# Node rows fetched for 128 partitions, and two small tables read from PSUM, in a seven-pass graph network

**Profiler page.** One profiled execution on the slowest core, in us unless ns is written; L12 is line 12 of the kernel. 1 busy time (PEld: TensorE's weight loads), 2 busy tenths in 40 slices (PEclk: granted clock), 3 DMA queues, 4 the chain that ended last, 5 costly groups with the idle time before them and its releaser, 6 DMA issues.

```text
span 8368.5 us, 68014 instructions
## 1 busy us (share of the span) xinstructions
PE 3184.3 (38%) x15108; PEld 1686.2 (20%) x15108; DVE 5602.6 (67%) x10686; ACT 2322.6 (28%) x6710; POOL 5450.6 (65%) x5372
## 2 busy tenths in 40 slices
PE   3677656666600000110000020000036777667777
PEld 1333333333300000000000010000023444334433
DVE  5666656666477777657777758888875555455554
ACT  1000000000245555435555534555530000000000
POOL 4777767777466666546666646666646666676666
PEclk9777777777755555555555555555557888778887
DMA  2222222222244444334444434444422222222222
GB/s 79 94 97 95 93 80 97 96 95 95 83 137 139 142 140 142 117 120 140 143 142 141 136 108 138 141 140 143 142 62 94 96 94 95 83 91 96 96 94 87
DMA packets 371897, 929.28 MB, mean 111 GB/s; under 512 B 107787, under 2 KB 140629, under 8 KB 371751
## 3 DMA queue, kind: packets, MB, share of 16 engines
q0 software_dynamic: 220208, 517.27, 21.8%
q1 hardware_dynamic: 151543, 410.66, 12.9%
HBM read 520.70 MB, written 406.64 MB: 111 GB/s over the span
## 4 chain that ended last, share of the span: by engine, by line
DVE 21%; issue 20%; another core or an unknown queue 19%; POOL 18%; PE 16%; ACT 3%; DMA 2%; SPq 1%; DVEq 0%; ACTq 0%; POOLq 0%
POOL arena L1653 18%; PE banks_ps L1393 6%; DVE outs L656 4%; DVE work L789 3%; PE cin_ps L1393 3%; DVE work L672 3%; PE cout_ps L1393 2%; DVE pair_ps L749 2%; DVE bias L672 1%; DVE pair_ps L746 1%; PE banks_ps L1357 1%; DVE work L785 1%; DVE UA L751 1%; DVE arena L682 1%
## 5 line engine op out<-in xcount | busy, mean ns | idle before, releaser
L1653 POOL DMA_INDIRECT arena<-table,near_idx x5002 | 5060.9, 1012 | 2263.2 <-issue 1494.7
L1393 PE MATMUL banks_ps<-arena,work 125*128 125x384 bf16 x6750 | 1486.1, 369 | 539.7 <-issue 431.6
L1370 PE MATMUL cin_ps<-ident,tails 128*128 128x128 f32 x9 | 2.7, 439 | 3658.4 <-DVE tails L911 3658.4
L1143 ACT ACTIVATE arena<-banks_ps,tile_base 125x128 bf16<-125x128 f32 x432 | 158.9, 368 | 3506.9 <-remote 2414.6
L1393 PEld LDWEIGHTS banks_ps<-arena,work 125*128 125x128 bf16 x6750 | 697.1, 106 | 1245.3 <-issue 847.7
L672 DVE TENSOR_TENSOR work<-arena 125x640 bf16<-125x640 bf16 x1890 | 914.1, 484 | 40.6 <-ACT arena L1143 33.9
L789 DVE TENSOR_TENSOR_SCAN work<-banks_ps,work 128x1024 f32<-128x1024 f32 x336 | 769.6, 2291 | 11.5
L1370 PEld LDWEIGHTS cin_ps<-ident,tails 128*128 128x128 f32 x9 | 1.5, 212 | 3659.6 <-DVE tails L911 3659.6
L746 DVE COPY_PREDICATED pair_ps<-near_late,pair_ps 128x896 f32<-128x896 uint8 x336 | 368.4, 1097 | 527.9 <-remote 311.8
L656 DVE SCALAR_TENSOR_TENSOR outs<-outs,same,arena 128x128 f32<-128x128 f32 x1568 | 543.9, 347 | 219.6 <-DMA arena<-table,near_idx 173.4
L656 DVE SCALAR_TENSOR_TENSOR outs<-outs,fence,arena 128x128 f32<-128x128 f32 x1568 | 545.2, 348 | 118.0 <-DMA arena<-table,near_idx 81.2
(11 more groups left out here) (243 smaller groups left out, 5140.6 us busy)
## 6 DMA issues: line engine op xcount, KB each, us to landing
rows_plain<-outs SPq DMA_DIRECT2D x448, 448.0 KB
rows_att<-outs SPq DMA_DIRECT2D x336, 504.0 KB
arena<-table,near_idx POOLq DMA_INDIRECT x5002
table<-arena SPq DMA_DIRECT2D x18, 500.0 KB
qtable<-arena SPq DMA_DIRECT2D x33, 250.0 KB
table<-H SPq DMA_DIRECT2D x24, 250.0 KB
arena<-qtable,near_idx POOLq DMA_INDIRECT x168
arena<-rows_plain,last_i POOLq DMA_INDIRECT x100, 3.3
```

Source lines behind the costliest of these rows:

```text
L1393: ins = pe.matmul(pick_bank[u], hot_src[k][u][:, t, :], parts3[:, :, t, :], start=(t == 0), stop=(t == NB - 1))
L1653: pool.indirect_dma_start(dst, None, tab, bass.IndirectOffsetOnAxis(ap=idx, axis=0))\
```

**Starting point.**

- time, median of 3 (lowest to highest): 8386.17 us (8375.25 to 8396.43)
- profiled execution, its time / its span: 8370.12 us / 8368.5 us
- VectorE busy: 5602.6 us (67%)
- GpSimd busy: 5450.6 us (65%)
- PE busy (weight loads beside it): 3184.3 us (38%) (1686.2 us)
- ScalarE busy: 2322.6 us (28%)
- edge gathers of the ring (L1653, table): 5002, minimum 942, median 949, longest 5085 ns
- node row fetches after sum and max passes: 100, median 1203 ns
- node row fetches after attention passes: 75, median 1203 ns
- degree comparisons L708, 64 and 49 wide: 112 each, mean 619 and 511 ns
- bias multiply L724: 112, mean 959 ns

**Reference program.**

```python
def sage_conv(x, src, dst, Wl, b, Wr):            # passes 0, 1: sum / degree
    agg = segment_sum(x[src], dst)
    deg = segment_sum(ones(E), dst)
    return (agg / maximum(deg, 1.0)[:, None]) @ Wl + b + x @ Wr

def transformer_conv(x, src, dst, ...):           # passes 2, 3; pass 4 adds edge_bias[edge_type]
    alpha = sum(q[dst] * k[src], -1) * SCALE
    a = exp(alpha - segment_max(alpha, dst)[dst])
    a = a / segment_sum(a, dst)[dst]
    return segment_sum(v[src] * a[:, :, None], dst) + x @ sw + sb

def gin_layer(h, src, dst, W, b):                 # passes 5, 6: max
    agg = segment_max(h[src], dst)
    agg = where(isfinite(agg), agg, 0)
    return (h + agg) @ W + b
```

**Change tried.** The node row fetch covers all 128 partitions: `last_rows` spans the whole arena in its partitions, the index tile is cleared at the start, so that partitions 125 to 127 fetch row 0, and the readers still take the first 125 partitions. The number table and the edge bias table are copied once each into columns of a PSUM tensor that the first two passes leave free; the degree comparison, the type comparison and the bias multiply read them there. The bias table is laid out in its copy with the types innermost, in the order in which the multiply reads it.

```diff
-        last_rows = arena[0:NP, 0:NB * AW]
+        last_rows = arena[:, 0:NB * AW]
 ...
         def node_rows(k):
             w = AW if KINDS[k] == ATT else D
+            return last_rows[0:NP, 0:NB * w].rearrange("p (i f) -> p i f", f=w)
+
+        def all_rows(k):
+            w = AW if KINDS[k] == ATT else D
             return last_rows[:, 0:NB * w].rearrange("p (i f) -> p i f", f=w)
 ...
+        iota_ps = flag_ps[:, 384:384 + LO]
+        ebias_ps = flag_ps[:, 448:448 + HEADS * TYPES].rearrange("p (h k) -> p h k", k=TYPES)
 ...
+            step(v.memset(last_i[:, :], 0))
 ...
             step(v.tensor_copy(lo_iota[:, :], lo_iota_i[:, :]))
+            v.wait_ge(s_far, 1)
+            step(v.tensor_copy(iota_ps, lo_iota[:, :]))
 ...  hots
-                                lo_iota[:, 0:width].unsqueeze(1).to_broadcast([P, GROUP, width]),
+                                iota_ps[:, 0:width].unsqueeze(1).to_broadcast([P, GROUP, width]),
                                 ALU.is_equal).then_inc(s_hot, 1)
 ...  edge_bias
-                                    lo_iota[:, 0:TYPES].unsqueeze(1).to_broadcast([P, GROUP, TYPES]),
+                                    iota_ps[:, 0:TYPES].unsqueeze(1).to_broadcast([P, GROUP, TYPES]),
                                     ALU.is_equal).then_inc(s_bias, 1)
 ...
-                                    ebias[:, :, :].rearrange("p k h -> p h k").unsqueeze(1).to_broadcast(
-                                        [P, GROUP, HEADS, TYPES]), ALU.mult).then_inc(s_bias, 1)
+                                    ebias_ps.unsqueeze(1).to_broadcast([P, GROUP, HEADS, TYPES]),
+                                    ALU.mult).then_inc(s_bias, 1)
 ...  prepare_weights
                 v.wait_ge(s_weights, 16 * N_WEIGHTS)
+                step(v.tensor_copy(ebias_ps, ebias[:, :, :].rearrange("p k h -> p h k")))
 ...  fetch_nodes
-                        fetch(node_rows(k)[:, i, :], rows[KINDS[k]], last_i[0:NP, i:i + 1], s_node[b])
+                        fetch(all_rows(k)[:, i, :], rows[KINDS[k]], last_i[:, i:i + 1], s_node[b])
```

**Effect.** Run time stayed within half a per cent, up by 0.48%.

The changed kernel takes 8434.88 us (median of 11 runs, 8421.71 to 8466.44) against 8396.56 us before (11 runs, 8375.25 to 8419.97): ratio 1.0048, 95% interval 1.0032 to 1.0065. It is 0.5% slower, where 0.9% faster was forecast.

What follows compares the result with a forecast made beforehand. The prediction took GpSimd, issuing one gather after another, to bound most of the four sum and max passes. Terms of 32 + 15 + 30 us, less 2 for a wait and copies, gave 75 us saved: 8311 us, between 8245 and 8365.

Steps and rivals of the forecast that it cites:

- The first term: Node fetches after the passes: 128 instead of 125 partitions saves 39 us of GpSimd time, 32 us counted as gain.
- The second term: Sum passes: tables in PSUM stop SBUF contention, gathers fall by 27 and 50 us, 15 and 30 us counted.
- The third term: Bias multiply: contiguous table instead of strided, 959 ns toward 619, frees 38 us of VectorE hidden behind GpSimd; no gain.
- The rival that was named: Picking passes: shifted rhythm lowers TensorE's granted clock, some thirty exposed picks cost 114 us, ending at 8425 us; slower given 0.04.

**Why the prediction was wrong.**

**What happened.** The kernel got 0.48% slower because of the faster node fetch. While 128-partition fetches were issued back to back, one every 1.25 us (1.50 before), semaphore updates, mostly those by which PE releases ScalarE, came through up to some 12 us late, the latest only after the last fetch. PE then stood idle (11.41 us in the stage after pass 0) and worked longer at 1.2 GHz. The seven stages behind the passes (from the first node fetch to the next pass's first gather) took 618.5 us and not 576.5. With the 128-partition fetch alone the kernel took 8535.44 us against 8501.12 (ratio 1.0046), the whole loss; with the tables alone in PSUM it took 8498.61 (0.9999); and with 0.14 us or more put between the fetches of the whole change it took 8389.51 against 8387.35 (1.0002).

The forecast was 75 us faster, the result is 38 us slower. By these ratios the node fetch, forecast to gain 32 us, lost some 39, and the tables, forecast to gain 43 with the cost of their copies, gained about 1, which is within the noise.

**The first term, 32 us gained on the node fetches, is the step that failed most.** The size at the engine was right: 944 ns and not 1203, 25 fetches in 31.2 us and not 37.4, 45 us in all stages (39 forecast; the fetches after attention passes take 944 ns too, not the 1022 assumed). Putting nearly all of it on the path was the error. VectorE's waits for node rows were read as waits of the path, but in the stage after pass 0 the work behind VectorE was the slower one: before the change a block of four node tiles took PE 7.59 us at 1.2 GHz, while four fetches took 6.0. A faster supply could win little there beyond its first block, which reached VectorE 6.3 us after the first fetch and not 7.8. With a wait put after every four fetches, the fetches of the stage after pass 2 took 57.4 us and not 37.7, and the stage was no longer (100.8 us against 102.3). The forecast had noticed that PE and ScalarE pace some attention stages and had not looked at the clock of PE just there: 0.50 of full speed, 1.2 GHz, in the windows from 1110 to 1145 us, PE having stood idle for 14.83 us before its first matmul of the stage. And it had no term for what the faster issuing would do to the updates of other engines.

What the term is worth without that side effect stays open. With that pause in the whole change, which keeps the updates in time, the stages are 7.5 us shorter than before (569.0 against 576.5, one profile each) and the kernel is no faster. With the 128-partition fetch alone and the same pause, the tables left in SBUF, the kernel took 8468.68 us against 8501.12, a gain of the size that was forecast; but its one profile is of an execution some 50 us slower than that median and doesn't show where the gain comes from. Single stages vary without any late update: the one after pass 1 took from 108.5 to 137.4 us in the profiles that have none.

**The second term, 45 us from undisturbed gathers, was right at the engine and worth nothing at the end.** GpSimd's gathers fell from 724.5 to 703.5 us in pass 0 and from 753.5 to 690.6 in pass 1 (forecast: 27 and 50 us less), and the passes, up to the first node fetch, took 1033.5 and 1024.8 us against 1030.7 and 1021.8. The forecast had counted 45 of its 77 us as gain, as GpSimd looked 91 and 95% occupied, and had kept back the rest because the picks through PE could bind next. Nothing was left as gain, and the waits point that way: GpSimd also waits for the indices that ScalarE stages, ScalarE waits for PE's transposes of the picks, and those releases come late too. GpSimd's wait for indices grew by 75.5 us in pass 1 (45.1 to 120.6). An engine can be occupied at 95% in the mean and still sit in a loop that others close. The traces show where the time went; that these waits set the length of the pass is argued, as no run took them away.

The Trainium skill, SBUF — State Buffer, section Who interferes with whom, says that a VectorE operation with two SBUF inputs contends with a GpSimd operation that reads SBUF, and that one with a single SBUF input doesn't, outside VectorE's two-port modes. The traces agree: with one input in PSUM the mean gather of pass 1 went from 1.107 to 1.024 us. The same section says that PE and ScalarE never wait on anyone for SBUF; what held them up here is no such port by that rule, and the runs don't show what it is.

**The third term was right.** The bias multiply fell from 959 to 614 ns (the 619 ns of the degree comparison were forecast), and that it brings nothing by itself fits the kernel with the tables alone in PSUM, which took 8498.61 us against 8501.12.

**The rival that was named had a part of the truth.** It had TensorE's clock fall in the picking passes. In a window inside pass 1 the granted clock did fall, from 0.78 to 0.73, but the passes kept their length; the clock that cost time is that of the stages between them, where after PE's gap it stayed at 1.2 GHz longer.

**What to carry to other kernels.**

Before a faster supply is counted as gain, find the slowest consumer of the stage at the clock it really has there, and look for its own spacing in the timeline. When an engine that only issues work speeds up, look in the trace after for waits that end with an update which fits no instruction, and where they end relative to the last issue. A short pause between issues is a cheap test: if the loss goes with the pause, the back-to-back issuing is the cause.

**What was not expected of the hardware.**

While GpSimd issued 128-partition indirect DMAs 1.25 us apart, releases by PE reached ScalarE up to 11.8 us after the end of the matmul in the stage after pass 0, and ScalarE waited up to 16.3 us in others. In the changed kernel the longest wait of each of five stages ended 2.9 to 3.6 us after the last issue; shorter ones ended during the issuing. VectorE's own updates were late as well, by 3.1 us once in the stage after pass 3; so the update itself can be held, and the modelled ends of matmuls are not the explanation. At 1.39 us with a short GpSimd instruction and a wait for it between the fetches, at 1.50 us with 125 partitions, and with pauses of 1.7 us or more after every four, such waits of over 1 us were absent in all seven stages. The runs don't tell whether the spacing or GpSimd's own wait is what lets the updates through, nor what in GpSimd's issuing holds them.

In the passes, where GpSimd issues 128-partition gathers, such waits stood in the kernel before already: ScalarE's on the picks' path in pass 1 add up to 495.6 us in 32 waits, the longest 28.4 us, and they are part of the 19% that the chain of the page before puts to an unknown queue. They were there to be seen before the change, as a warning of what a faster issue in the stages would meet.
